# Nine feed-forward groups of whole experts in place of seven groups of 512 columns

**Profile.** How to read it: one execution, slowest core, us unless ns; L and a number is a source line. 1 busy time by engine, 2 the same in 40 slices (tenths; PEclk the granted TensorE clock), 3 DMA queues, 4 the chain that set the end, 5 groups by cost and what they waited for, 6 DMA issues and landing times.

```text
span 364.8 us, 9985 instructions
## 1 busy us (share of the span) xinstructions
PE 297.8 (82%) x2711; PEld 159.9 (44%) x2711; DVE 313.3 (86%) x1330; ACT 181.3 (50%) x696; POOL 223.1 (61%) x650
## 2 busy tenths in 40 slices
PE   3235486787788988998899989998899889999994
PEld 2123332344344544454444545454455444555452
DVE  2888999999999989998999989998999899996560
ACT  4657665765464554545444544545454545453230
POOL 3888877776676766676577656765667557740000
PEclk9999998889989999999999999999999999999999
DMA  6994761402531222422333233322221213327343
GB/s 162 245 256 112 218 229 26 120 2 65 109 60 36 46 54 42 54 54 43 58 58 58 43 58 58 58 43 47 48 52 37 60 29 57 58 55 106 58 69 78
DMA packets 83326, 28.43 MB, mean 78 GB/s; under 512 B 76866, under 2 KB 82788, under 8 KB 83300
## 3 DMA queue, kind: packets, MB, share of 16 engines
q1 hardware_dynamic: 83300, 28.13, 37.2%
HBM read 12.39 MB, written 1.05 MB: 37 GB/s over the span
## 4 chain that ended last, share of the span: by engine, by line
DVE 58%; issue 16%; PE 10%; POOL 6%; ACT 3%; DMA 2%; DVEq 1%; SPq 1%; POOLq 0%; ACTq 0%
DVE hid L755 12%; DVE base L658 8%; DVE hid L765 8%; DVE cubic L634 4%; PE ps_gate L860 3%; DVE slope L626 3%; PE ps_up L860 3%; PE ps_out L897 2%; DVE qdp L652 2%; DVE y L666 2%; DVE pk L642 2%; DVE q_raw L669 2%; DVE dsum L650 2%; DVE q_new L674 2%; DVE wd L695 2%
## 5 line engine op out<-in xcount | busy, mean ns | idle before, releaser
L897 PE MATMUL ps_out<-wd,hidT 128*128 128x512 f16 x224 | 77.7, 381 | 0.7 <-DMA hidT<-hid 0.7
L755 DVE SCALAR_TENSOR_TENSOR hid<-ps_up,comb,silu 128x96 f32<-128x96 f32 (+2 forms) x288 | 68.7, 297 | 6.4 <-issue 3.3
L852 PE MATMUL ps_scan<-th_lo,coup_hi 128*128 128x32 f16 x256 | 43.7, 184 | 35.9 <-POOL th_lo L401 35.2
L502 ACT ACTIVATE th_hi<-y 128x64 f16<-128x64 f32 x96 | 24.4, 254 | 93.3 <-DVE y L666 93.3
L847 PE MATMUL ps_scan<-th_hi,coup_hi 128*128 128x32 f16 x256 | 46.2, 183 | 20.4 <-ACT th_hi L502 15.2
L899 PE MATMUL ps_out<-wd,hidT 128*128 128x256 f16 x224 | 61.2, 273 | 0.0
L765 DVE TENSOR_TENSOR hid<-hid 128x256 f16<-128x256 f32 x112 | 48.6, 466 | 8.1 <-ACT hid L556 8.1
L401 POOL TENSOR_TENSOR th_lo<-th,th_hi 128x64 f16<-128x64 f32 x128 | 47.1, 368 | 9.5 <-ACT th L503 6.3
L847 PEld LDWEIGHTS ps_scan<-th_hi,coup_hi 128*128 128x128 f16 x256 | 25.8, 101 | 53.8 <-ACT th_hi L502 39.7
L848 PE MATMUL ps_scan<-th_hi,coup_hi 128*128 128x32 f16 x256 | 44.8, 178 | 0.0
L850 PE MATMUL ps_scan<-th_hi,coup_lo 128*128 128x32 f16 x256 | 44.8, 178 | 0.0
(11 more groups left out here) (114 smaller groups left out, 808.5 us busy)
## 6 DMA issues: line engine op xcount, KB each, us to landing
stage_g<-in_L_ffn_w_gate_dram SPq DMA_DIRECT2D x8, 384.0 KB, 5.5
stage_u<-in_L_ffn_w_up_dram SPq DMA_DIRECT2D x8, 384.0 KB, 6.5
stage_d<-in_L_ffn_w_down_dram SPq DMA_DIRECT2D x4, 768.0 KB, 6.3
out_dram<-x_tok SPq DMA_DIRECT2D x32, 32.0 KB, 1.6
x_tok<-in_x_dram SPq DMA_DIRECT2D x4, 224.0 KB, 6.0
hidT<-hid SPq DMA_TRANSPOSE x56, 3.1
stage_g<-in_L_ffn_ws_gate_dram SPq DMA_DIRECT2D x2, 256.0 KB, 4.1
stage_u<-in_L_ffn_ws_up_dram SPq DMA_DIRECT2D x2, 256.0 KB, 3.0
```

What stands on the lines that cost most here:

```text
L755: last = stt(out=hid[:, g % HS, a:b], in0=up_bank(g)[:, a:b], scalar=CSCALE if e is None else comb[:, e:e + 1], in1=silu_slot(g)[:, a:b], ...
L852: mm(acc, coup_hi[:, 0, to], th_lo[:, 0, :], start=False, stop=False)
L897: mm(ps_out[:, :], hidT[:, g, i, :], wd[:, tile, :, :].rearrange("p a h -> p (a h)"), start=(g == 0 and i == 0), stop=False, skip_group_ch ...
```

**Starting point.**

| | us |
|---|---|
| median of 3 runs | 366.47 (366.24 to 366.53) |
| profiled execution | 366.65 |
| its span in the profile | 364.8 |
| VectorE (DVE) busy | 313.3 (86%) |
| TensorE (PE) busy | 297.8 (82%) |
| GpSimd (POOL) busy | 223.1 (61%) |
| ScalarE (ACT) busy | 181.3 (50%) |

**Computes.**

```python
# state q, p: [32, 256]; 32 time steps; x: [32, 32, 256]
def step(q, p, drive):                      # classical RK4, four derivative stages a step
    dq = q - q**3/3 - p + drive + tanh(q) @ coupling.T + bias
    dp = EPS * (q + ALPHA - BETA * p)       # DT = 0.01; q and p are clipped to +-20 after the step
h = trace of q over the 32 steps            # [32, 32, 256]
# feed-forward on every token of h: 32 experts of 96 columns (top 4, weights renormalised), one shared of 512
g, u   = h @ w_gate[e], h @ w_up[e]
routed = sum_e comb[:, e] * (silu(g) * u) @ w_down[e]
shared = (silu(h @ ws_gate) * (h @ ws_up)) @ ws_down
out = x + shared + routed
```

**Patch.** Eight groups of four whole experts (384 columns) and one of the shared 512 replace the seven groups of 512. The down projection comes seven blocks later in place of six, the room of a VectorE stage is 1350 in place of 1180, silu has as many buffers as hid, and the shared group has two products of 256 columns in place of four of 128. The transposing DMA is issued once a group, nine times a chunk.

```diff
-GT = 4
-GC = GT * P
-NG = (E * I + SI) // GC
+GC = 512
+GW = [4 * I] * (E // 4) + [SI]
+NG = len(GW)
+GO = [sum(GW[:g]) for g in range(NG)]
+GTS = [w // P for w in GW]
+SLOTS = [slice(j * 4 * I, (j + 1) * 4 * I) for j in range(HS)] + [slice(HS * 4 * I, HS * 4 * I + SI)]
...
-        DOWN_LAG = 6
+        DOWN_LAG = 7
-        BLOCK = 3 * H * GT + 2 * 3 * NH * GC
+        BLOCKS = [3 * H * GTS[(b - DOWN_LAG) % NG] + 2 * 3 * NH * GW[b] for b in range(NG)]
...
         def segments(g):
-            out, unit, end = [], g * GC, (g + 1) * GC
-            while unit < end:
-                e = unit // I
-                stop = min(end, (e + 1) * I if e < E else unit + GC // 4)
-                out.append((e if e < E else None, unit - g * GC, stop - g * GC))
-                unit = stop
-            return out
+            if g == NG - 1:
+                return [(None, 0, SI // 2), (None, SI // 2, SI)]
+            return [(4 * g + j, j * I, (j + 1) * I) for j in range(4)]
...
-        VECTOR_ROOM, SCALAR_ROOM = 1180, 1220
+        VECTOR_ROOM, SCALAR_ROOM = 1350, 1220
...
-            at = place(SCALAR, scalar_load, SCALAR_ROOM, ("high", g, 0), GC, at + 1)
+            at = place(SCALAR, scalar_load, SCALAR_ROOM, ("high", g, 0), GW[g], at + 1)
             for j in range(2):
-                at = place(VECTOR, vector_load, VECTOR_ROOM, ("low", g, j), GC // 2 + 60, at + 1 - j)
+                at = place(VECTOR, vector_load, VECTOR_ROOM, ("low", g, j), GW[g] // 2 + 60, at + 1 - j)
...
-                return mm(ps[:, :], tok[:, n, :], w[:, n, g * GC:(g + 1) * GC], start=(i == 0), stop=(i == 3 * NH - 1))
+                return mm(ps[:, 0:GW[g]], tok[:, n, :], w[:, n, GO[g]:GO[g] + GW[g]], start=(i == 0), stop=(i == 3 * NH - 1))
```

More of the change, by code:

```diff
@@ L28 @@
 SW = NH * B
-GT = 4
-GC = GT * P
-NG = (E * I + SI) // GC
-NGR = E * I // GC
+GC = 512
[3 more added lines that the diff above has]
+GTS = [w // P for w in GW]
 UW = 8 * I
@@ L38 @@
          (4, GATE), (4, UP), (1, DOWN), (2, DOWN), (3, DOWN), (4, DOWN)]
-HID = NG * GC
+HID = sum(GW)
 STG = 4 * SPC
@@ L116, in build @@
         wd = sb("wd", [P, HID // P, 2, H], F16)
[L118 to L121, removed]
+        silu = sb("silu", [P, HS * 4 * I + SI])
+        hid = sb("hid", [P, HS * 4 * I + SI])
+        hid16 = sb("hid16", [P, 2 * HID], F16)
+        hidT = sb("hidT", [P, 2 * HID // P, P], F16)
         logit = sb("logit", [P, E + TOPK])
@@ L174, in up_bank, with slot, hid_half, hidT_tiles @@
             return ps_up[g % 2 if g < NG - 1 else 2]
-        def silu_slot(g):
-            return silu[:, g % 3 if g < NG - 1 else 3, :]
+        def slot(g):
+            return SLOTS[g % HS if g < NG - 1 else HS]
+        def hid_half(g, low, a=0, b=None):
+            return hid16[:, 2 * GO[g] + low * GW[g] + a:2 * GO[g] + low * GW[g] + (GW[g] if b is None else b)]
+        def hidT_tiles(g, low):
+            at = 2 * GO[g] // P + low * GTS[g]
+            return hidT[:, at:at + GTS[g], :]
         def first(c):
@@ L191, in split_for_group @@
         def split_for_group(g):
-            return max(split_count(u, UP) for u in range(min(NU - 1, ((g + 1) * GC - 1) // UW) + 1))
+            return max(split_count(u, UP) for u in range(min(NU - 1, (GO[g] + GW[g] - 1) // UW) + 1))
         def split_for_tile(t):
@@ L241, in slot_at @@
         def slot_at(b, columns):
-            at = (b * BLOCK + columns) / (NG * BLOCK)
+            at = b // NG + (sum(BLOCKS[:b % NG]) + columns) / sum(BLOCKS)
             return int(at) * STG + sum(at % 1 >= end for end in ENDS)
@@ L247, in build @@
             cols = 0
-            for i in range(GT):
+            for i in range(GTS[(b - DOWN_LAG) % NG]):
                 if b >= DOWN_LAG:
@@ L254, in build @@
                     MATRIX[slot_at(b, cols)].append(("gate", b, i))
-                cols += GC
+                cols += GW[b % NG]
             for i in range(3 * NH):
@@ L305, in build @@
         for g in range(NG):
-            at = place(SCALAR, scalar_load, SCALAR_ROOM if g < NG - 1 else 2 * SCALAR_ROOM, ("silu", g, 0), GC,
+            at = place(SCALAR, scalar_load, SCALAR_ROOM if g < NG - 1 else 2 * SCALAR_ROOM, ("silu", g, 0), GW[g],
                        min(after("gate", g), STG - 1))
@@ L368, in turn @@
                     sp.wait_ge(down_mm, NG * (f - 1) + g + 1)
-                sp.dma_start_transpose(hidT[:, g, :, :], hid16[:, g, :, :].rearrange("p a c -> p (a c)"))\
+                sp.dma_start_transpose(hidT[:, 2 * GO[g] // P:2 * GO[g] // P + 2 * GTS[g], :],
+                                       hid16[:, 2 * GO[g]:2 * GO[g] + 2 * GW[g]])\
                     .then_inc(hidT_in[g], 16)
@@ L543, in silu_of @@
                 act.wait_ge(gate_mm, NG * f + g + 1)
[L545 to L549, removed]
+                if HS <= g < NG - 1:
+                    act.wait_ge(hid_ok, NG * f + g - HS + 1)
+                elif g < HS and not first(f):
+                    act.wait_ge(hid_ok, NG * f + g - HS)
+                nc.scalar.activation(silu[:, slot(g)], ps_gate[g % 2][:, 0:GW[g]], ACT.Silu, scale=1 / WSCALE)\
                     .then_inc(silu_ok, 1)
@@ L555, in hidden_high @@
                     act.wait_ge(hidT_in[g], 16 * f)
-                nc.scalar.activation(hid16[:, g, 0, :], hid[:, g % HS, :], ACT.Copy).then_inc(hhi_ok, 1)
+                nc.scalar.activation(hid_half(g, 0), hid[:, slot(g)], ACT.Copy).then_inc(hhi_ok, 1)
             def route_tanh(f):
@@ L749, in hidden @@
                         dve.wait_ge(route_step, LINKS * (f + 1))
-                    if g >= HS:
+                    if HS <= g < NG - 1:
                         dve.wait_ge(hlo_ok, 2 * (NG * f + g - HS + 1))
-                    elif not first(f):
-                        dve.wait_ge(hlo_ok, 2 * (NG * f + g - (NG - HS) + 1))
+                    elif g < HS and not first(f):
+                        dve.wait_ge(hlo_ok, 2 * (NG * f + g - HS))
                 e, a, b = segments(g)[j]
-                last = stt(out=hid[:, g % HS, a:b], in0=up_bank(g)[:, a:b],
-                           scalar=CSCALE if e is None else comb[:, e:e + 1], in1=silu_slot(g)[:, a:b],
+                last = stt(out=hid[:, slot(g)][:, a:b], in0=up_bank(g)[:, a:b],
+                           scalar=CSCALE if e is None else comb[:, e:e + 1], in1=silu[:, slot(g)][:, a:b],
                            op0=ALU.mult, op1=ALU.mult)
@@ L763, in hidden_low @@
                     dve.wait_ge(hhi_ok, NG * f + g + 1)
-                half = slice(j * GC // 2, (j + 1) * GC // 2)
-                tt(hid16[:, g, 1, half], hid[:, g % HS, half], hid16[:, g, 0, half], ALU.subtract).then_inc(hlo_ok, 1)
+                a, b = j * GW[g] // 2, (j + 1) * GW[g] // 2
+                tt(hid_half(g, 1, a, b), hid[:, slot(g)][:, a:b], hid_half(g, 0, a, b), ALU.subtract).then_inc(hlo_ok, 1)
             def finish(f, j):
@@ L892, in unit @@
                             pe.wait_ge(res_ok, f)
-                    tile, final = g * GT + i, g == NG - 1 and i == GT - 1
+                    tile, final = GO[g] // P + i, g == NG - 1 and i == GTS[g] - 1
                     if first(f):
                         pe.wait_ge(w_lo_ok, split_for_tile(tile))
-                    mm(ps_out[:, :], hidT[:, g, i, :], wd[:, tile, :, :].rearrange("p a h -> p (a h)"),
+                    mm(ps_out[:, :], hidT_tiles(g, 0)[:, i, :], wd[:, tile, :, :].rearrange("p a h -> p (a h)"),
                        start=(g == 0 and i == 0), stop=False, skip_group_check=True)
-                    last = mm(ps_out[:, H:2 * H], hidT[:, g, GT + i, :], wd[:, tile, 0, :],
+                    last = mm(ps_out[:, H:2 * H], hidT_tiles(g, 1)[:, i, :], wd[:, tile, 0, :],
                               start=False, stop=final, skip_group_check=True)
-                    if i == GT - 1:
+                    if i == GTS[g] - 1:
                         last.then_inc(down_mm, 1)
```

**After the run.** Run time went up by 4.6%.

The changed kernel takes 383.13 us (median of 4 runs, 382.32 to 384.16) against 366.50 before (median of 4 too): ratio 1.0456, 95% interval 1.043 to 1.0482, 16.6 us slower. The profiled execution took 382.32 us, with a span of 380.5. Lines of the changed kernel stand eight further down: the product is L763, the residual L773.

What follows compares the result with a forecast made beforehand. VectorE and TensorE were both taken as nearly full, each stage ending with the later. 1.3 us more per chunk, 9 us over seven, partly given back by ScalarE, left 6.5 us on 366.50: 373 us, range 361 to 379.

Steps and rivals of the forecast that it cites:

- the uneven stages: VectorE's stages 6, 9 and 13 get no item, 5, 10 and 14 get 1.6 to 1.7 us each; net 1.3 us per chunk.
- TensorE's own work is unchanged: TensorE keeps its columns: 384-column matmuls take 0.16 us against 0.21 for 512, the sum stays, the tail hardly changes.
- VectorE has 0.7 us less to do in a chunk: VectorE's feed-forward work: products save 1.2 us a chunk, four more residual instructions cost 0.5, net 0.7 less.
- A steady chunk gets 1.3 us longer, through stages left empty by the tables: Three empty stages idle VectorE some 0.9 us each, less 0.7 idled before: 2.0 us, against 0.7 us less work.
- Shorter ScalarE instructions ahead of the tanh give 2.5 us back: ScalarE's shorter instructions give back some of the 9 us loss, so 6.5 us is taken.
- Seven chunks lose alike, 9 us: The net loss of 1.3 us per chunk is counted over seven chunks, 9 us.
- The strongest way to the other side: Empty stages run well under 2 us, imbalance costs nothing, 0.7 us saved in seven chunks: 361.5 us; chance of faster 0.27.

**Why the prediction had the direction right and the size wrong.**

The prediction was 373 us, range 361 to 379, and slower the likeliest; the time is 383.13, outside the range. The direction was right, but mostly for another reason than the uneven stages that it gave. The main cause of the measured loss is a pair of TensorE's waits that the prediction did not have. Seven of the shorter blocks are a shorter lag, which brings the down projection of group 2 forward from stage 2 to stage 0 of the next chunk, while its transpose is still held in the DMA queue behind a weight load that itself waits; and the up projection of group 6 needs a bank that the last product of group 4 has not yet read. Issuing that load later gave 4.9 us back, a third rotating bank 5.2, both together 9.3 of the 16.6. In the trace of the kernel before, the first of these waits, for the transpose, is 0.7 us in all and the second does not occur; with both edits it is the same.

*TensorE's own work is unchanged.* A matmul of 384 columns was to take 0.16 us. They start 0.16 us apart, and the tail, which is TensorE's, took 41.01 us against 41.14. This step held.

*VectorE has 0.7 us less to do in a chunk.* Fewer split products were to save 1.2 us and more residuals to cost 0.5. Products fell by 10.9 us in eight chunks, 1.4 each, and residuals rose by 6.1, 0.8 each: 0.6 less. This step held for these groups; it did not shorten the chunk.

*A steady chunk gets 1.3 us longer, through stages left empty by the tables.* The tables are as forecast, with no feed-forward item on VectorE in stages 6, 9 and 13, and chunks 4 to 7 got 1.2 us longer each. But the terms inside it were off, so that the sum came this close is luck. An empty stage was put at 2.0 us; two of the three take 1.57 and the third 1.92, or 1.57 too with the third bank. The stage with two residuals and four products was to need about 2.75 (1.1 and 1.65) and took 2.47. Part of the sum was the bank wait instead: 1.0 to 1.2 us of TensorE's time in each chunk, worth 0.34 us of the chunk when the bank was added. Evening VectorE's tables alone (a room of 1150 in place of 1350) gained 0.4 us in all, while the wait for the bank grew from 9.0 to 12.3 us; on top of the other two edits it gained 2.75 us, 0.26 a steady chunk. The remaining 0.6 us of the steady excess no run separated.

*Shorter ScalarE instructions ahead of the tanh give 2.5 us back.* No such gain shows. In chunk 4 the tanh starts 0.22 to 0.26 us after the start of the state write in fifteen of the sixteen stages of both kernels; in stage 1 it starts 0.92 us after it, against 0.76 before.

*Seven chunks lose alike, 9 us.* This is the step that failed. The prediction took a chunk to last 38.8 us from 65 us on and multiplied a steady chunk's loss of 1.3 us by seven. But in the kernel before chunks 1 and 2 took 43.8 and 43.1 us, while weights are still split there. The five later chunks lost 5.65 us where the sum had 6.5, and chunks 1 and 2 lost 10.1 together where it had 2.6: no term stood for what the new lag and the new groups wait for in the first pass. In chunk 2 TensorE stood 3.67 us before a down projection; with the load issued later that stage fell from 7.19 to 3.27 us. In chunk 1 it stood 1.91 us before an up projection, behind two weight splits that VectorE does first; with the third bank the coupling of that stage started at 77.92 us in place of 80.88.

Why such a wait costs the scan, although it stands before feed-forward work: in the trace the next coupling is behind it in TensorE's order. The Trainium skill says as much (PSUM — Partial Sum Buffer, Engine vs sequencer instructions): matmuls start and complete in program order. The trace agrees: in chunk 1 the state was written at 77.39 us, and the coupling started 3.49 us later, behind the up matmul that had waited until 79.63.

The same small gap in every chunk has a general reading in the Trainium skill (Perfetto Trace Analysis, Optimization Strategy): the same gap repeating on the engine that should be saturated can mean that there are too few buffers for the next tile. The trace agrees: a gap of 1.0 to 1.2 us before the up projection in each steady chunk was gone with one more bank.

*The clock* may add to the first chunks and was in no term. Between 40 and 120 us the granted clock stands below 1.00 in every 20 us window of the changed kernel (0.91, 0.92, 0.84, 0.90), which comes to 17 us at 1.2 GHz (each window's missing share, doubled, times 20); before, the stretch from 60 to 120 us had 10 us of it. With both edits it is 7 us between 40 and 80 us and none up to 140. How much of the gain of the two edits came through the clock was not measured apart. Two runs with both edits point to a small share: at a mean granted clock of 0.991 and 0.980 they took 373.69 and 373.56 us. The changed kernel took 382.32 us at 0.978 and 384.16 at 0.967.

*The strongest way to the other side*, a faster kernel because empty stages run far under 2 us and imbalance costs nothing, had its condition come true (1.57 us), and the time still rose.

What stays open: with all three edits the kernel is at 371.06 us, about 4.2 above the kernel before measured beside it (366.83). In the profiles about 0.6 us in each of chunks 3 to 7 and 2.1 in chunks 1 and 2 together, less 0.5 in the tail, make up that rest. The tables still have uneven stages there, but that they are the cause was not tested. Nor was the lag itself: that it brings the down projection of group 2 forward is read from the tables, and no kernel with a longer lag was run.

**What to carry to other kernels.**

When groups get shorter, every distance that was counted in groups gets shorter too: the lag of a later step, the depth of rotating buffers, the place of a load in a queue. Follow each such distance in stages, in the first pass as well as in the steady one, before multiplying a steady chunk's difference by the number of chunks. And before calling a table uneven, look for the one item that another engine waits for: here one more buffer for it was worth 5.2 us, and evener tables 0.4 alone and 2.75 after the waits were gone.

**What the runs showed of the hardware that was not expected.**

A small VectorE instruction took longer in an empty stage than right behind others. In the steady chunk of the changed kernel the slope instruction on 128x64 f32 takes 0.36 us in the empty stage 6 and 0.21 us right behind four products in stage 5:

```profile
275.39 0.21 DVE L634 SCALAR_TENSOR_TENSOR slope<-pk,y 128x64 f32<-128x64 f32 x1
...
276.47 0.36 DVE L634 SCALAR_TENSOR_TENSOR slope<-pk,y 128x64 f32<-128x64 f32 x1
```

Whether the neighbour or the wait for an input makes the difference, no run separated. In whole steady chunks VectorE's busy time fell only from 35.7 to 35.5 us, less than the 0.6 us that its feed-forward groups lost, which fits: emptying a stage need not free all of the time that its items took.
